# Six either-or decisions of an FFN: from a nested program of TensorE to six in a row

## The edit

TensorE's program makes each of the six decisions by itself, over the steps of its own stage; behind each, both sides meet again. Nothing else is touched.

```diff
             def chosen(i):
                 either_way(i, lambda: run(i, True), lambda: run(i, False))
 
-            def second_exact():
-                run(1, True)
-                for i in range(2, len(LOOKS)):
-                    chosen(i)
-
-            def second_general():
-                for i in range(1, len(LOOKS)):
-                    run(i, False)
-
-            chosen(0)
-            either_way(1, second_exact, second_general)
+            for i in range(len(LOOKS)):
+                chosen(i)
```

## The program it belongs to

```python
g = jnp.einsum('th,ih->ti', xf, gate_w) * gate_s
u = jnp.einsum('th,ih->ti', xf, up_w) * up_s
hdn = jax.nn.silu(g) * u
out = jnp.einsum('ti,hi->th', hdn, down_w) * down_s
# gate_w, up_w (1408, 512), down_w (512, 1408): integers from -1 to 1, as f32
```

## The kernel as it stood

| | |
|---|---|
| runs | 186.75, 187.3, 213.87 us; median 187.3 us |
| profiled execution, its own time | 188.04 us |
| its span on the slowest core (core 4) | 186.3 us (cores: 183.0 to 186.3) |
| TensorE (PE) busy | 174.9 us, 94%, 1490 matmuls |
| VectorE / ScalarE / GpSimd busy | 141.0 / 128.9 / 56.0 us |
| chain of waits that ended last | PE 70%, DVE 9%, ACT 8%, DMA 5%, issue 2% |
| instruction queue q8 | 17 packets, 0.28 MB |

### Its profile

The page is one execution under the profiler, slowest core; times in us unless marked ns, Lnnn a source line. Parts: engine busy times, 40 slices in busy tenths (PEclk is TensorE's granted clock), DMA queues, the critical chain, the costliest instruction groups (busy, mean ns, idle before and its releaser), DMA issues.

```text
span 186.3 us, 3889 instructions; the slowest of 8 cores (183.0 to 186.3 us)
## 1 busy us (share of the span) xinstructions
PE 174.9 (94%) x1490; PEld 118.5 (64%) x1490; DVE 141.0 (76%) x309; ACT 128.9 (69%) x216; POOL 56.0 (30%) x78
## 2 busy tenths in 40 slices
PE   7979999999999999999999998997999999999970
PEld 7966544465544455567686555965989989764640
DVE  2449779968899567997999699979799859990160
ACT  2779699789699768587898687492995599432000
POOL 2007040399600552754437505020205000000080
PEclk9996999999999999999999999999999999999998
DMA  5999542300542500571121090046000000000023
GB/s 93 283 276 351 169 192 86 139 4 0 225 167 77 209 0 14 215 241 44 62 58 60 11 380 7 18 150 230 4 0 4 0 5 0 4 0 4 4 106 126
DMA packets 5127, 18.70 MB, mean 100 GB/s; under 512 B 624, under 2 KB 880, under 8 KB 3952
## 3 DMA queue, kind: packets, MB, share of 16 engines
q1 hardware_dynamic: 4960, 18.35, 29.3%
q10 hardware_dynamic: 144, 0.02, 0.1%
HBM read 17.32 MB, written 1.05 MB: 99 GB/s over the span
## 4 chain that ended last, share of the span: by engine, by line
PE 70%; DVE 9%; ACT 8%; DMA 5%; POOL 2%; issue 2%; SPq 0%; DVEq 0%; ACTq 0%; POOLq 0%
PE main L440 14%; PE main L573 12%; PE main L477 10%; PE sc_ps L573 9%; PE main L731 8%; DMA raw<-w_k 5%; DVE kvq_up L1108 3%; PE sc_ps L731 3%; PE main L418 2%; PE sc_ps L440 2%; PE main L457 2%; ACT att_h L765 2%; ACT kvq_up L765 2%; PE sc_ps L457 1%; DVE xb L1073 1%
## 5 line engine op out<-in xcount | busy, mean ns | idle before, releaser
L477 PE MATMUL main<-xto_region,kvq_up 128*128 128x512 f16 x84 | 18.4, 379 | 0.0
L573 PE MATMUL main<-pre_v,kvq_up 128*128 128x256 f16 x96 | 14.6, 273 | 1.0 <-issue 1.0
L573 PE MATMUL main<-pre_v,gate_region 128*128 128x256 f16 x96 | 14.4, 272 | 0.5 <-DVE h L1361 0.4
L731 PE MATMUL main<-stacks,att_h 128*128 128x512 f16 x66 | 14.7, 379 | 0.0
L1108 DVE SCALAR_TENSOR_TENSOR kvq_up<-raw,w_scale,kvq_up 128x2048 f16<-128x2048 f32 (+2 forms) x7 | 12.0, 1729 | 3.1 <-ACT kvq_up L765 3.1
L477 PEld LDWEIGHTS main<-xto_region,kvq_up 128*128 128x128 f16 x84 | 8.2, 100 | 9.4
L1520 POOL TENSOR_TENSOR xa<-xa,u_sb 128x512 f32<-128x512 f32 x3 | 3.8, 1266 | 34.5 <-DVE u_sb L1388 34.4
L1405 POOL TENSOR_TENSOR tmp<-kd_region,tmp 128x512 f16<-128x512 f32 x7 | 9.5, 1356 | 12.9 <-DVE xb L1073 7.7
L608 PE MATMUL sc_ps<-ones 128*128 128x128 f32 x70 | 11.7, 345 | 1.1 <-DVE ones L1207 1.1
L608 PEld LDWEIGHTS sc_ps<-ones 128*128 128x128 f32 x70 | 11.4, 259 | 1.1 <-DVE ones L1207 1.1
L573 PE MATMUL sc_ps<-pre_v,kvq_up 128*128 128x256 f16 x80 | 12.0, 273 | 0.0
(11 more groups left out here) (227 smaller groups left out, 441.2 us busy)
## 6 DMA issues: line engine op xcount, KB each, us to landing
raw<-w_gate SPq DMA_DIRECT2D x2, 1024.0 KB, 4.8
raw<-w_up SPq DMA_DIRECT2D x2, 1024.0 KB, 4.8
xa<-x_pre SPq DMA_DIRECT2D x2, 512.0 KB, 8.2
raw<-w_v SPq DMA_DIRECT2D x2, 512.0 KB, 11.3
xb<-x_own SPq DMA_DIRECT2D x1, 1024.0 KB, 14.6
raw<-w_q SPq DMA_DIRECT2D x1, 1024.0 KB, 16.6
raw<-w_u SPq DMA_DIRECT2D x1, 1024.0 KB, 6.3
raw<-w_o SPq DMA_DIRECT2D x1, 1024.0 KB, 4.8
```

What stands on the lines that cost most here:

```text
L477: last = nc.tensor.matmul(ps[:], weight(m, s, c)[:, g * P:(g + 1) * P], a[w][:, c, :], start=(c == 0 and n == 0), stop=(c == DC - 1 and n ...
L573: last = nc.tensor.matmul(ps[:, i * HALF:(i + 1) * HALF], weight(m, w, c)[:, cc * P:(cc + 1) * P], x2t[part][:, cc, tok], start=(part == 0 ...
L731: last = nc.tensor.matmul(ps[:, a:b], h_t[s][:, c, tile(t)], weight("down", w, c)[:, a:b], start=(c == 0 and n == 0), stop=(c == FC - 1 an ...
```

## Timing with the edit

The edit cost 2.8% of the run time.

The changed kernel takes 192.76 us (median; 191.47 to 195.79), the kernel before 187.29 us: a ratio of 1.028, 95% interval 1.022 to 1.035. It is slower by 5.3 us; the prediction was 187.5 us.

A forecast was written before the change was run, and what follows sets the result against it. The prediction took TensorE to bound the kernel from FFN step 4 to the last down matmul. One added jump of 0 to 0.3 us gave 187.3 + 0.2 = 187.5 us, range 186.5 to 188.8 us.

The forecast's parts named there:

- TensorE bounds this stretch, no matmul goes, and one jump moves onto the path: From FFN step 4 to the last down matmul: TensorE limits, matmuls stay, one jump is added at steps 15 to 16.
- The new jump costs 0 to 0.3 us, as the jump from step 21 to down showed no idle time: Border of steps 15 and 16: likeliest cost 0 to 0.3 us, judged by the jump over steps 16 to 21.
- The other measure, a pause of 0.96 us at the start of step 4: Jump into step 4: 0.35 us of waiting and 0.96 us with only issue holding TensorE, DMA engines 91% busy.
- The other jumps stay what they were: Rest of TensorE's program: no term for other jumps changing cost; only the new and the last one were considered.
- The jump behind the last matmul is not on the path: End of the kernel: this jump goes, with no gain counted, as the path is already in eviction and store.
- The strongest way to the other side: Every long jump empties TensorE's instruction stream; the new one costs three times 0.96 + 0.35 us: 191.2 us, 2.1% slower.
- slower by over 2%: Whole kernel: the outcome of a time more than 2% above the kernel before, given a chance of 0.03.

## Afterwards

### Why the prediction was wrong

The main cause of the 5.3 us is two stops of TensorE for instructions. In the changed program the jump over the general side of steps 4 to 15 and the one over the general side of steps 16 to 21 both land beyond the block that is fetched ahead, take 3.3 to 3.9 us each, and leave TensorE idle for 2.4 to 2.9 and 2.1 to 2.7 us on every core. With 100 instructions that never run put in front of the second of these jumps, its pause vanished on all cores (ratio to the kernel before 1.013 instead of 1.028). With the side that the first one passes cut so that it jumps over 210 instructions and not 642, the first pause vanished and the second fell to 0.9 to 1.2 us (0.997). With 200 instructions that never run put into the side that the second one passes in that kernel, the second pause was back at 2.5 to 2.8 us (1.011).

Point by point:

- *TensorE bounds this stretch, no matmul goes, and one jump moves onto the path.* Right: the same 1490 matmuls run, and the new jump stands at the border of steps 15 and 16.
- *The new jump costs 0 to 0.3 us, as the jump from step 21 to down showed no idle time.* This step failed: it cost 2.4 to 2.9 us. The two jumps were not alike. The one taken as a measure passed 307 instructions and landed in the next block of 16 KB, 0.3 us; the new one passes 642, more than two blocks. The sum took its price from a jump that looked the same in the code, without asking where its target lies. A far jump stood in the profile of before, the one behind the last matmul: 3.9 us on the line of the branch itself, which is not counted as busy time. The other measure, a pause of 0.96 us at the start of step 4, was not the price of a jump. On that core (core 4) the jump ahead of step 4 took 0.3 us:

```profile
L597 PEldq COMPARE_BRANCH  x1: 325/325/325, 124.3 to 124.3; - x1
```

The pause ended 1.3 us after a block of instructions had landed that was asked for at 126.39 us, within step 4, where no jump was taken. It fits a wait for that block, which was not tried by itself; of the other seven cores one paused there, for 0.29 us.
- *The other jumps stay what they were.* This was not said, but the sum rests on it, and it failed. Taking code out of the program moves all code behind it: the jump ahead of down, unchanged, went from 0.3 us to between 3.3 and 3.9 us, and TensorE paused 2.1 to 2.7 us.
- *The jump behind the last matmul is not on the path.* Failed, in the other direction. With that jump alone made short in the kernel before, the time fell by 1.2% (0.5 to 1.8%), and the tail from the last matmul to the end fell from between 5.6 and 6.2 us to between 3.9 and 4.3 us. In the changed kernel it is 3.9 to 4.1 us, so the change gains about 1.7 us here.
- *The strongest way to the other side: a jump over a long side empties TensorE's instruction stream, 191.2 us.* This is nearest to what came, and all of "slower by over 2%" had a chance of only 3%. But it is not every jump over a long side: the one over 307 instructions took 0.3 us in the kernel before. And that its 191.2 us lie near the measured time is luck: its price, three times 0.96 + 0.35 us for one jump, is put together from two pauses beside which no jump took over 0.33 us, where in fact two jumps made pauses of 2.6 and 2.5 us.
- *The clock* was no term of the sum at all. Around the end of a pause the granted clock fell from full (2.4 GHz) to half (1.2 GHz) for 3.4 us on some cores. The windows of the slowest core show it: length, matmuls (x), clock; in order, a stretch of step 13 to 15, the one behind the first pause, the next one, and the one behind the second pause.

```profile
146.09:150.85 4.76, 4.76 (x46) 4.27 (x46) 3.43 (x12) 2.67 (x6) 0.00 (x0) 1.00 0.02 3
154.09:158.85 4.76, 4.76 (x29) 3.64 (x30) 4.29 (x7) 2.04 (x5) 0.00 (x0) 0.64 0.01 2
158.85:163.00 4.15, 4.15 (x42) 3.74 (x40) 0.00 (x0) 3.34 (x8) 0.00 (x0) 1.00 0.00 0
169.02:173.00 3.98, 3.98 (x12) 1.47 (x13) 2.82 (x8) 1.04 (x4) 0.00 (x0) 0.60 0.00 0
```

In 4.76 us 46 matmuls ran at the full clock and 29 behind the pause; a fall costs 1.6 to 1.7 us (5.15 us from 154.09 to 159.24 us for two steps that take 3.49 us at the full clock; behind the second pause, 6.91 us for 24 matmuls that take 5.34). In the profiled execution it came twice on core 6, once on cores 0, 1 and 3, and not on the others. The spans follow it: 194.0 us with two falls, 187.9 to 190.6 us with one, 186.6 to 187.8 us with none. The time is that of the slowest of the 8 cores, so such a core sets it.

The sum as it came, with the pauses of the slowest core: +2.6 and +2.5 us of pauses, -1.7 us of tail, and 1.6 to 3.2 us of low clock on the slowest core: +5.0 to +6.6 us, for 5.3 us measured. That last term is a range, as how often the clock fell on the slowest core is seen in the profiled execution only.

### What to carry to other kernels

The code of a side that never runs has a price: here a taken jump took 0.2 to 0.4 us into a block of instructions that was already there, and over 3 us beyond it. So put the side that runs where the program goes straight on, or keep the other short. When code is added or taken out, look at the duration of every branch behind it, as they move together; the branch's own line shows it, while the list of waits may name a semaphore that had nothing to do with it. And ask what the program's last jump delays: here a long one during the last stores made the kernel 1.2% longer.

### What the runs showed of the hardware

- A jump on TensorE took 0.2 to 0.4 us into a block that was there, 2.0 to 2.4 us where that block was still on its way, and 3.3 to 4.0 us beyond it, whether it passed 307, 507, 642, 742 or 1297 instructions. The Trainium skill, "Runtime: NRT & Kernel Launch", section "Instruction fetch mechanics", has a taken branch out of its two-page window wait for a DMA fetch; the traces agree, with over 3 us for each such jump here.
- One packet of 16,384 bytes was asked for 0.9 to 1.5 us after such a far jump began, and took 0.9 to 1.6 us. Of all 48 slow jumps in the traces of these runs, the 8 of 2.0 to 2.4 us among them, each ended 1.4 to 1.5 us after its packet had landed.
- Around the end of a pause of 2.1 to 2.9 us the clock fell to half for 3.4 us on some cores and not on others, at the same length of pause: with the first pause alone on 5 of 8 cores, with the second alone on 4, with both on 4 (on one of them twice). Where the longest pause in the FFN was 0.9 to 1.2 us, it fell on none.
